# Expert outputs scattered by token from the expert tiles, and a last pass that loads plain blocks of rows

**Profile.** One profiled execution on the slowest core, in us unless ns is written; L12 is line 12 of the kernel. 1 busy time (PEld: TensorE's weight loads), 2 busy tenths in 40 slices (PEclk: granted clock), 3 DMA queues, 4 the chain that ended last, 5 costly groups with the idle time before them and its releaser, 6 DMA issues. The chain is left out here.

```text
span 6996.2 us, 189373 instructions
## 1 busy us (share of the span) xinstructions
PE 6273.7 (90%) x70396; PEld 3713.7 (53%) x70396; DVE 5545.6 (79%) x8020; ACT 3817.1 (55%) x4278; POOL 3960.8 (57%) x2298
## 2 busy tenths in 40 slices
PE   4888888988887989999999999999999999787894
PEld 1333333333333435666666666666666666444684
DVE  5999999999997458888888888888888888555332
ACT  3555554555553435667676666666766676333120
POOL 1656656656654005767677676776767677233217
PEclk9998999999998988999999999999999999766897
DMA  2222222222222660010100101010010100422344
GB/s 90 79 76 77 79 77 76 82 73 76 83 74 78 186 179 9 11 39 9 41 9 18 32 9 39 11 33 17 16 33 11 39 9 23 145 98 93 122 130 144
DMA packets 239555, 441.80 MB, mean 63 GB/s; under 512 B 36012, under 2 KB 149584, under 8 KB 238147
## 3 DMA queue, kind: packets, MB, share of 16 engines
q1 hardware_dynamic: 226370, 396.23, 17.8%
q0 software_dynamic: 12288, 33.57, 1.4%
HBM read 311.89 MB, written 117.78 MB: 61 GB/s over the span
## 5 line engine op out<-in xcount | busy, mean ns | idle before, releaser
L1249 DVE TENSOR_REDUCE at_mx<-at_ps_m 128x1 f32<-128x512 f32 x4184 | 2784.9, 691 | 519.4 <-PE at_ps_m L1340 436.2
L1239 ACT ACTIVATE at_ex<-at_ps_s,score_scale 128x1024 f32<-128x1024 f32 x2048 | 2276.1, 1114 | 1124.0 <-PE at_ps_s L1366 839.9
L1212 POOL TENSOR_TENSOR at_es<-at_ex 128x1024 f32<-128x1024 f32 x960 | 2281.3, 2378 | 936.2 <-ACT at_ex L1239 933.2
L1340 PE MATMUL at_ps_m<-at_k_max,at_q 96*32 96x512 f16 x16736 | 1814.7, 387 | 27.3 <-DVE at_identm L1276 17.3
L584 POOL TENSOR_TENSOR l_st<-l_st,l_bcb 128x1024 f32<-128x1024 f32 x512 | 1203.9, 2351 | 883.7 <-DVE l_last L485 567.0
L1366 PE MATMUL at_ps_s<-at_q,at_k_main 99*32 99x512 f16 x16392 | 1360.0, 381 | 23.0 <-issue 23.0
L1382 PE MATMUL at_ps_o<-at_ex,at_v 128*32 128x256 f32 x16384 | 1326.6, 381 | 13.1 <-issue 13.1
L507 DVE TENSOR_TENSOR_SCAN l_st<-l_dec,l_last,l_psd 128x512 f32<-128x512 f32 x1024 | 1249.2, 1259 | 1.5 <-ACT l_dec L392 1.3
L674 PE MATMUL l_psy<-l_st,l_ident 128*128 128x512 f32 x2064 | 1005.5, 636 | 231.5 <-POOL l_st L584 230.5
L674 PEld LDWEIGHTS l_psy<-l_st,l_ident 128*128 128x128 f32 x2064 | 409.4, 203 | 807.1 <-issue 490.1
L1340 PEld LDWEIGHTS at_ps_m<-at_k_max,at_q 96*32 96x32 f16 x16736 | 605.5, 95 | 357.9 <-DVE at_mx L1249 64.9
(11 more groups left out here) (262 smaller groups left out, 5440.5 us busy)
## 6 DMA issues: line engine op xcount, KB each, us to landing
l_bcb<-bc_rows SPq DMA_DIRECT2D x259, 512.0 KB, 3.7
at_v<-v_rows SPq DMA_DIRECT2D x36, 512.0 KB, 4.4
et_xt<-x_sorted SPq DMA_DIRECT2D x72, 256.0 KB, 2.8
y_sorted<-et_yo SPq DMA_DIRECT2D x72, 256.0 KB, 2.1
v_rows<-qkv_vt SPq DMA_DIRECT2D x64, 256.0 KB, 2.9
at_k_max<-k_parts SPq DMA_DIRECT2D x108, 128.0 KB, 2.8
at_k_main<-k_parts SPq DMA_DIRECT2D x108, 128.0 KB, 2.8
at_q<-q_parts SPq DMA_DIRECT2D x198, 64.0 KB, 2.0
```

Of the source, the lines that this page charges most:

```text
L1212: g.tensor_tensor(es[:, i % ES], ex[:, e], ex[:, e + 1], ALU.add).then_inc(es_ready, 1)
L1239: nc.scalar.activation(ex[:, k % EX], ps_s[:, k % 2], ACT.Exp, scale=scale_col).then_inc(ex_ready, 1)
L1249: v.tensor_reduce(mx[:, par, u // (2 * QT), u % (2 * QT):u % (2 * QT) + 1], ps_m[:, slot % BANKS], AX.X, ALU.max)\
L1340: ins = t.matmul(ps_m[rows, slot % BANKS], q_st[c % QB][0:3 * HD, s, q * P + rows.start:q * P + rows.stop], k_max[:, s, kc * T:(kc + 1) * ...
```

**Starting point.**

- time, median of 3 (lowest to highest): 6994.47 us (6991.35 to 6995.05)
- profiled execution: its time: 6998.04 us
- profiled execution: span, granted clock: 6996.2 us, 0.931
- last store of the expert stage issued: 6816.9 us
- first and last gather of the last pass: 6820.5 and 6983.2 us
- busy in the span: PE, DVE, POOL, ACT: 90%, 79%, 57%, 55%

**Task.**

```python
# x: (2, 256, 64, 64), so 2 * 4096 tokens of 256 channels; t: the tokens after attention
def _moe(tokens, router_w, w1, b1, w2, b2):
    logits = tokens.astype(jnp.float32) @ router_w.astype(jnp.float32).T
    probs = jax.nn.softmax(logits, axis=-1)
    rw, re = jax.lax.top_k(probs, 2)
    rw = rw / jnp.maximum(rw.sum(-1, keepdims=True), 1e-12)
    combine = jnp.zeros((N, E), tokens.dtype).at[jnp.arange(N)[:, None], re].set(rw)
    out = tokens
    for e in range(E):                       # 8 experts, 256 -> 256 -> 256
        h = jax.nn.gelu(tokens @ w1[e] + b1[e], approximate=False)
        y = h @ w2[e] + b2[e]
        out = out + combine[:, e:e + 1] * y
    return out

t = t + _moe(_ln_t(t), router_w, w1, b1, w2, b2)
```

**Patch.** The routing stage appends two floats to every row that it scatters: the token's number and its first expert. For it `x_sorted` and its row buffers become 258 wide, and VectorE writes the two columns for each chunk, ahead of the scatters. The rows that pad a segment get numbers from past the tokens. The table of each token's place in sorted order, and the five VectorE steps that made it, go. In the expert stage VectorE works out for each tile, in four small steps, the row of `y_slots` at which each result belongs (the token's number, 8192 rows further on if the tile's expert is not the token's first one, a spare row for padding), and GpSimd scatters the tile's results there with two indirect DMAs of 128 rows, three tiles behind its weight copy, in place of SyncE's plain store. The last pass loads a chunk with two plain DMAs of SyncE from `y_slots`, up to three chunks ahead, and does no gathers. The diff, cut:

```diff
+            sp.wait_ge(tail_ready, 2)
             for n in range(E_):
-                sp.dma_start(x_sorted[E_ * SEG + n * ROWS:E_ * SEG + (n + 1) * ROWS].rearrange("(h p) c -> p h c", p=P), zeros[:])\
+                sp.dma_start(x_sorted[E_ * SEG + n * ROWS:E_ * SEG + (n + 1) * ROWS].rearrange("(h p) c -> p h c", p=P), tail_rows[:])\
...
@@ -1811,6 +1811,10 @@
                 v.tensor_reduce(at[:, g], hit[:], AX.X, ALU.add).then_inc(place_steps, 1)
                 dve.wait_ge(place_steps, 4 * g + 4)
                 v.tensor_copy(seg_place[:, g], at[:, g]).then_inc(place_ready, 1)
+                if g >= 2:
+                    dve.wait_ge(scattered[g % 2], 16 * SCATTERS * (g // 2))
+                v.tensor_copy(rows[:, g % 2, :, C], token[:, g])
+                v.tensor_copy(rows[:, g % 2, :, C + 1], idf[:, :, 0]).then_inc(named, 1)
...
+                v.tensor_copy(expert_at, tab[:, 3])
                 v.tensor_copy(tile_at[:], tab[:, 2:4]).then_inc(table_ready, 1)
-                step(v.tensor_tensor(shift_of[:], ends[:], tiles[:], ALU.subtract))
-                step(v.scalar_tensor_tensor(out=shift_of[:], in0=shift_of[:], scalar=float(ROWS), in1=seg_of[:, 0],
-                                            op0=ALU.mult, op1=ALU.subtract))
-                step(v.tensor_tensor(moved[:], pick[:].rearrange("p c r t e -> p (c r t) e"),
-                                     shift_of[:].unsqueeze(1).to_broadcast([P, NCH * 2 * TT, E_]), ALU.mult))
-                step(v.tensor_reduce(move[:], moved[:], AX.X, ALU.add))
-                v.tensor_tensor(place[:].rearrange("p c r t -> p (c r t)"), at[:].rearrange("p c r t -> p (c r t)"), move[:],
-                                ALU.add)
...
                 j = g % 2
                 pool.wait_ge(place_ready, g + 1)
                 pool.wait_ge(rows_copied, g + 1)
+                pool.wait_ge(named, g + 1)
...
+    slot_steps = sem("slot_steps")
+    slot_ready = sem("slot_ready")
     y_stored = [sem(f"y_stored{j}") for j in range(YS)]
...
+                    sp.wait_ge(slot_ready, i - XS + 1)
                 row = sp.value_load(tile_at[0:1, 0, i:i + 1], min_val=0, max_val=E_ * SEG + (E_ - 1) * ROWS)
                 sp.dma_start(xt[:, i % XS], x_sorted[bass.ds(row, ROWS)].rearrange("(h p) c -> p h c", p=P))\
                     .then_inc(x_loaded[i % XS], 16)
-
-            def store(i):
-                sp.wait_ge(yo_ready, i + 1)
-                sp.dma_start(y_sorted[i * ROWS:(i + 1) * ROWS].rearrange("(h p) c -> p h c", p=P), yo[:, i % YS])\
-                    .then_inc(y_stored[i % YS], 16)
...
             for i in range(TILES):
                 if i + AHEAD < TILES:
                     load(i + AHEAD)
-                if i:
-                    store(i - 1)
-            store(TILES - 1)
             for j in range(YS):
-                sp.wait_ge(y_stored[j], 16 * (TILES // YS))
...
+            def scatter(i):
+                pool.wait_ge(slot_ready, i + 1)
+                pool.wait_ge(yo_ready, i + 1)
+                for h in range(HT):
+                    nc.gpsimd.indirect_dma_start(y_slots[:, :], bass.IndirectOffsetOnAxis(slot[:, i % YS, h:h + 1], 0),
+                                                 yo[:, i % YS, h], None).then_inc(y_stored[i % YS], 16)
+
             for i in range(TILES):
                 e = pool.value_load(tile_at[0:1, 1, i:i + 1], min_val=0, max_val=E_ - 1)
                 if i >= 2:
                     pool.wait_ge(h_ready, KT * (i - 1))
                 nc.gpsimd.tensor_copy(w1t[:, i % 2], w1[:, bass.ds(e, 1)].rearrange("p o k c -> p (o k) c")).then_inc(w1_copied, 1)
+                if i >= LATE:
+                    scatter(i - LATE)
+            for i in range(TILES - LATE, TILES):
+                scatter(i)
 
         @block.scalar
...
 
+            def find_slots(i):
+
+                if i >= YS:
+                    dve.wait_ge(y_stored[i % YS], 16 * HT * (i // YS))
+                v.tensor_scalar(other[:, i % 2], xt[:, i % XS, :, C + 1], expert_at[:, i:i + 1], float(B * L), ALU.not_equal,
+                                ALU.mult).then_inc(slot_steps, 1)
+                v.tensor_scalar(spare[:, i % 2], xt[:, i % XS, :, C], float(2 * B * L), float(i * ROWS), ALU.is_ge, ALU.mult)\
+                    .then_inc(slot_steps, 1)
+                dve.wait_ge(slot_steps, 3 * i + 2)
+                v.tensor_tensor(other[:, i % 2], other[:, i % 2], spare[:, i % 2], ALU.add).then_inc(slot_steps, 1)
+                dve.wait_ge(slot_steps, 3 * i + 3)
+                v.tensor_tensor(slot[:, i % YS], other[:, i % 2], xt[:, i % XS, :, C], ALU.add).then_inc(slot_ready, 1)
...
-                    dve.wait_ge(y_stored[i % YS], 16 * (i // YS))
+                    dve.wait_ge(y_stored[i % YS], 16 * HT * (i // YS))
                 v.tensor_tensor(yo[:, i % YS], ps_y[:, i % 2], b2[:, bass.ds(e, 1)].to_broadcast([P, HT, C]), ALU.add)\
...
                 copy_x(i)
                 if i >= 2:
                     output(i - 2)
+                find_slots(i)
...
+            def load(c):
+                if c >= GS:
+                    sp.wait_ge(summed, c - GS + 1)
+                for r in range(2):
+                    sp.dma_start(got[:, c % GS, r * TT:(r + 1) * TT],
+                                 y_slots[r * B * L + c * T:r * B * L + (c + 1) * T].rearrange("(t p) c -> p t c", p=P))\
+                        .then_inc(gathered[c % GS], 16)
+
+            load(0)
             sp.dma_start(ident[:], w["ident"]).then_inc(w_loaded, 16)
+            for c in range(1, GS):
+                load(c)
             for c in range(NCH):
+                if c + GS < NCH:
+                    load(c + GS)
                 sp.wait_ge(yo_ready, c + 1)
                 sp.dma_start(out[c], yo[:, c % 2]).then_inc(stored[c % 2], 16)
             for j in range(2):
                 sp.wait_ge(stored[j], 16 * (NCH // 2))
-
-        @block.gpsimd
-        def _(pool):
-            for c in range(NCH):
-                if c >= GS:
-                    pool.wait_ge(summed, c - GS + 1)
-                for n in range(N):
-                    nc.gpsimd.indirect_dma_start(got[:, c % GS, n], None, y_sorted[:, :],
-                                                 bass.IndirectOffsetOnAxis(place[:, c, n // TT, n % TT:n % TT + 1], 0))\
...
         def _(pe):
             for c in range(NCH):
                 pe.wait_ge(diag_ready, c + 1)
...
+    token = np.arange((NCH + 1) * T).reshape(NCH + 1, T // P, P)
+    token[NCH] += B * L
...
-    x_sorted = dram("x_sorted", (E_ * (SEG + ROWS), C))
-    y_sorted = dram("y_sorted", (TILES * ROWS, C))
+    x_sorted = dram("x_sorted", (E_ * (SEG + ROWS), C + 2))
+    y_slots = dram("y_slots", (2 * B * L + TILES * ROWS + B * L, C))
```

More of the change, by code:

```diff
@@ L1452, in _, with route_layer @@
                             last_sums(k)
-def route_layer(nc, sems, ctx, x1, att, w, scale_col, own_bias, weights, base, share, place, tile_at, x_sorted):
+def route_layer(nc, sems, ctx, x1, att, w, scale_col, own_bias, weights, base, share, tile_at, expert_at, x_sorted):
     def sb(name, shape, dt=F32):
@@ L1481, in route_layer @@
     epsc = sb("eps", [P, 2])
-    zeros = sb("zeros", [P, ROWS // P, C])
+    tail_rows = sb("tail_rows", [P, ROWS // P, C + 2])
     dr = sb("dr", [H, 2, T])
@@ L1495, in route_layer @@
     rs = sb("rs", [P, T])
-    rows = sb("rows", [P, 2, TT, C])
+    rows = sb("rows", [P, 2, TT, C + 2])
+    token = sb("token", [P, NCH + 1, TT])
     lg = sb("lg", [P, TT, E_])
@@ L1510, in route_layer @@
     seg_place = sb("seg_place", [P, NCH, 2, TT], U32)
-    shift_of = sb("shift_of", [P, E_])
-    moved = sb("moved", [P, NCH * 2 * TT, E_])
-    move = sb("move", [P, NCH * 2 * TT])
     counts = sb("counts", [P, E_])
@@ L1576, in route_layer @@
     zeroed = sem("zeroed")
+    tail_ready = sem("tail_ready")
+    named = sem("named")
     WL = [(ones[:], w["ones"]), (ident[:], w["ident"]), (tri[:], w["tri"]), (count[:], w["count"]), (w_p[:], w["w_p"]),
           (w_r[:], w["w_r"]), (b_p[:], w["b_p"]), (iota[:], w["iota"]), (spread[:], w["spread"]), (spread3[:], w["spread3"]),
-          (consts[:], w["route"])]
+          (consts[:], w["route"]), (token[:], w["token"])]
     SCATTERS = 2 * TT
@@ L1604, in _ @@
                 sp.dma_start(dst, src).then_inc(big_loaded, 16)
-            sp.wait_ge(set_up, 1)
+            sp.wait_ge(tail_ready, 2)
             for n in range(E_):
-                sp.dma_start(x_sorted[E_ * SEG + n * ROWS:E_ * SEG + (n + 1) * ROWS].rearrange("(h p) c -> p h c", p=P), zeros[:])\
+                sp.dma_start(x_sorted[E_ * SEG + n * ROWS:E_ * SEG + (n + 1) * ROWS].rearrange("(h p) c -> p h c", p=P), tail_rows[:])\
                     .then_inc(zeroed, 16)
@@ L1614, in _ @@
                 row = sp.value_load(tail_at[0:1, e:e + 1], min_val=0, max_val=E_ * SEG - ROWS)
-                sp.dma_start(x_sorted[bass.ds(row, ROWS)].rearrange("(h p) c -> p h c", p=P), zeros[:]).then_inc(zeroed, 16)
```

(64 more changed lines are left out.)

**Estimate beforehand.** GpSimd's gathers were taken to bound the old last pass, then TensorE or the transfers, with TensorE full in the expert stage. 6994 - 75 (last pass) + 12 (scatters and columns) = 6931 us, between 6908 and 6968.

**Outcome.** New time over old: 0.9868, so faster.

The changed kernel takes 6903.68 us (median of 4, 6896.54 to 6904.72) against 6994.76 us for the kernel before on the same chip: a ratio of 0.9868, 95% interval 0.9851 to 0.9885, so about 91 us faster (80 to 104 by the interval). The profiled execution has a span of 6901.9 us, 94.3 us less than the one before.

What follows compares the result with a forecast made beforehand.

Steps and rivals of the forecast that it cites:

- GpSimd sets the pace of the old last pass: Last pass: eight gathers of 971 ns plus 0.30 us issue take 10.2 us a chunk, some 163 us for 16.
- TensorE then needs 5.4 us a chunk: Last pass without gathers: 72.6 us for 431 products at 32 a chunk gives 5.4 us a chunk on TensorE.
- The transfers need 5.2 us a chunk at 305 GB/s: Last pass without gathers: 1.57 MB a chunk at 155 GB/s over 0.51, about 305 GB/s, is 5.2 us.
- 5.5 us a chunk and a gain of 75 us: Last pass: 5.5 us a chunk, 88 us in all, so with the same start and end 75 us shorter.
- The start of the last pass stays as it was: Last pass: its start and end were taken as the same in the 75 us gain.
- GpSimd's scatters fit beside TensorE in the expert stage: Expert stage: one weight copy and two scatters, 3.2 us on GpSimd beside TensorE's 3.9 us a tile, fit barely.
- The rival, scatters held up by VectorE to 1.95 us each: Expert stage: tiles take 5.3 us, 72 cost some 104 us more, time about 7027 us; chance of slower 0.07.
- 12 us of price for the scatters and columns: Expert stage and routing: 8 us over the tiles, 3 us for a later last scatter, 1 us for added columns.
- The 8 us for the tiles: Expert stage: cost of the scatters over the 72 tiles, 8 us.
- The 1 us for the added columns in routing: Routing stage: cost of the added columns, 1 us.

**Why the direction was right and the size was wrong.**

The forecast was 6931 us, between 6908 and 6968; the kernel took 6903.68 us. The main cause of the gain is that the last pass no longer runs at the pace at which GpSimd issues indirect DMAs. Before, eight gathers a chunk at 0.97 us and 0.30 us of issue each made 10.2 us a chunk, with nothing else between them. With plain loads a chunk takes 4.0 us, and the stretch from the first product to the last add fell from 158.6 to 66.1 us. When the gathers were put back into the changed kernel with consecutive addresses, the time went to 7004.95 us, 0.19% above the kernel before; with the last pass changed alone the ratio was 0.9863, the same within the intervals as the whole change's 0.9868. So it was GpSimd's pace of issuing the gathers, not the order of the rows in memory and not the other parts of the change.

The forecast gain was 63 us (75 in the last pass, less a price of 12); the two traces differ by 94.3. Of the 31 us between, 17.5 are the pace of a chunk, 6.7 the start of the last pass, and 7.1 the price. The step that failed is the pace: both limits that were to take over from GpSimd, TensorE and the transfers, were put too high.

Point by point:

- GpSimd sets the pace of the old last pass, and taking the gathers away frees it: right.
- TensorE then needs 5.4 us a chunk: wrong, and the largest miss. That figure was TensorE's busy time in the old pass, where it worked in short bursts between gaps at a granted clock of 0.73 to 0.83, with 347 ns a record. In the pass after, with gaps of 0.2 us, it is granted 1.00 and a record takes 277 ns; with half the loads left out and no gaps, a record takes 275 ns and a chunk 3.57 us. With the gathers put back the clock fell to 0.70 to 0.84 and the record rose to 361 ns, so the low clock was a consequence of the very waits that the change removes. The trace of the kernel before held the sign: its chunks took from 3.82 to 6.16 us of TensorE for the same 32 records. The Trainium skill ("TensorE: Matmul & The Clock Gate", Part 1: The HAM clock gate) says that the array runs at 2.4 GHz when it has been busy and at 1.2 GHz otherwise. The trace agrees: the mean granted clock is 1.00 in the five 10 us windows of the dense pass from 6840 us on, and lies between the two levels, at 0.73 to 0.83, in the pass with gaps.
- The transfers need 5.2 us a chunk at 305 GB/s: wrong. The rate was worked out from a share of 0.51 at 155 GB/s, in a pass whose bytes were two thirds gathers. The plain pass moves 387 to 393 GB/s, so 1.57 MB take 4.0 us. In the old pass, between 6860 and 6940 us, the gathers moved 8.22 MB for 35.7% of the 16 engines' time, which is 288 GB/s at a full share; with consecutive addresses it was 7.87 MB for 34.6%, 284 GB/s. SyncE's loads and stores of the plain pass moved 15.39 MB in 40 us for 105.7%, 364 GB/s at a full share. So the indirect form was dearer per byte, whatever its addresses. That is only a part of the miss: with half the loads left out the plain form itself moved 11.07 MB in 40 us for 81.7%, and scaled up that is 339 GB/s, still short of the 387 to 393 that it reached when full. A busy share below 1 could not be scaled up, of the old form or of the new. The Trainium skill ("DMA: Bandwidth & Descriptors", Where 436 GB/s comes from) puts the ceiling of the DMA fabric at 435 GB/s and the limit of the memory for one core at about 358 GB/s. The trace stays below the first, and lies above the second with 387 to 393 GB/s for loads and stores together on this one core; here the measurement decides.
- So 5.5 us a chunk and a gain of 75 us: wrong in size for these two reasons. At 4.0 us a chunk the stretch from the first product to the last add gained 92.5 us.
- The start of the last pass stays as it was: wrong by 6.7 us. The first product used to wait for eight gathers in a row, 13.8 us after the stage's first DMA; with plain loads it comes after 7.0 us, and it waits for the diagonals, whose small identity matrix is loaded behind the first chunk (4.76 us).
- GpSimd's scatters fit beside TensorE in the expert stage: right. In 100 us of that stage there are 516 records of TensorE against 517 before; GpSimd is busy 66% of the time, a scatter takes 0.97 us, and TensorE is never idle. The rival, scatters held up by VectorE to 1.95 us each, did not come about: the slowest of the 144 took 0.98 us.
- 12 us of price for the scatters and columns: too high. The end of the expert stage, where three more scatters were left to issue and to land, cost 4.4 us (3 us were forecast). The 8 us for the tiles came to nothing: from the first to the last of the 72 adds it took 273.76 us before and 273.75 us after. The 1 us for the added columns in routing is not resolved: all that comes ahead of the expert stage's end is 0.5 us longer in the trace, but launches of the same code differ there by up to 9 us, so the smallness of this figure may be chance.

The two large misses have one form: both limits of the new pace were read from busy time in a stretch in which the engines were waiting. What bounds the last pass now are the transfers, narrowly: with half of the last pass's products left out a chunk still took 4.09 us, and with half of its loads left out it went to 3.57 us (one run each).

**What to carry to other kernels.**

When a stage is paced by GpSimd's indirect DMAs, and the same rows are written in an earlier stage where GpSimd has time beside a full TensorE (here 3.2 us of work in a tile of 3.9), scatter there and load plain blocks later: here 128 gathers at 1.25 us left the path, and 144 scatters cost 4.4 us at one end. To price what remains, don't take an engine's busy time or a transfer rate from a stretch in which it was starved; take the product's time from a dense stretch at full clock, and the rate from a stretch whose transfers are of the new form and saturate. Here the floors would then have been 3.8 and 4.0 us, not 5.4 and 5.2. The first stood in the trace before, in the chunks that ran at 3.82 us; the second is a figure of the changed kernel. The old last pass, with its transfers at half their share, could not give it.

**What the runs showed of the hardware that was not expected.**

- An indirect DMA of 128 rows of 1 KB costs GpSimd nearly the same as a gather from scattered rows, as a gather from consecutive rows, and as a scatter: medians of 0.946, 0.946 and 0.963 us, plus 0.30 us of issue. The means differ more, as some take up to 1.99 us: 0.98, 1.02 and 0.97 us here, 1.23 us for the routing stage's scatters before the change.
- Loads and stores of SyncE reached 387 to 393 GB/s on one core, with DMA shares above 1 in the profile, where indirect gathers needed about a fifth to a quarter more engine time per byte (284 to 288 GB/s scaled to a full share, against 339 with half the loads left out and 364 with all).
- The same products, 32 records a chunk, take 3.57 us without gaps, 3.81 us with a gap of 0.2 us between chunks, and 3.8 to 6.2 us in the old pass with gaps of several us: each is a reading of the same work. A gap that lowered the clock did not have to come from gathers: with half the products left out and the transfers setting the pace, the clock went down to 0.69 to 0.71 in two of six 10 us windows.
